# Cross-attention and top-2 expert layer on one core: tile order at both ends of attention and in the experts, and vector work moved to GpSimd

## What was changed

The order of the first tiles (loads, key and value groups, norms), the end of attention and the order of the expert tiles are changed; the second norm goes from VectorE to GpSimd, and so do the low parts of the last two experts, whose weights are loaded and split first. Idle matmuls (`keep_busy`) are added in several places, and the slot numbers for the gather are computed ahead of the tile counts.

```diff
-        HI_EARLY = [0, 0, 1, 1, 1, 1, 1, 0]
-        HI_LATE = 21
-        LO_EARLY = 9
-        LO_EACH = 3
-        START_IDLE, PLACE_IDLE, KEY_IDLE, ROUTE_IDLE, GATHER_IDLE = 7, 1, 1, 6, 10
+        EARLY_E = E - 2
+        SPLIT_ORDER = [*range(EARLY_E, E), *range(EARLY_E)]
+        SPLITS = [(e, c) for e in SPLIT_ORDER for c in range(PIECES)]
+        EARLY_SPLITS = PIECES * (E - EARLY_E)
+        HI_EARLY = [0, 1, 1, 1, 1, 1, 1, 5]
+        LO_COUNT = 1
+        LO_EARLY = 8
+        START_IDLE, PLACE_IDLE, VALS_IDLE, TAIL_IDLE, CHOICE_IDLE, ROUTE_IDLE, GATHER_IDLE, TURN_IDLE = 7, 1, 9, 3, 5, 14, 15, 3
+        def turned_rows(t):
+            return energy[:, 0, :] if t == NT - 1 else gate_bank[:]
+        def logits_of(t):
+            return (energy[:, 1, :] if t == NT - 1 else kv_bank if t == NT - 2 else small_bank)[:, 0:E]
...
+            sp.dma_start(res[:, 2:4, :], x_t[2:4].rearrange("t p d -> p t d")).then_inc(x_loaded[2], 16)
             sp.dma_start(ctx_sb[:, 2:NT, :], ctx_t[:, 2:NT, :]).then_inc(ctx_loaded[1], 16)
-            sp.dma_start(res[:, 2:NT, :], x_t[2:NT].rearrange("t p d -> p t d")).then_inc(x_loaded[2], 16)
+            sp.dma_start(res[:, 4:NT, :], x_t[4:NT].rearrange("t p d -> p t d")).then_inc(x_loaded[3], 16)
...
-            for e in range(E):
+            for e in SPLIT_ORDER:
                 sp.dma_start(w_raw[:, e, :, :], W_e[e].rearrange("(c p) h -> p c h", p=P)).then_inc(w_loaded[e], 16)
@@ gpsimd
+            def split_early_lo(i):
+                e, c = SPLITS[i]
+                pool.wait_ge(hi_split, i + 1)
+                pool.tensor_tensor(w_lo[:, e, c, :], w_raw[:, e, c, :], w_hi[:, e, c, :].bitcast(F32),
+                                   ALU.subtract).then_inc(early_lo_split, 1)
+            def norm2(t):
+                pool.wait_ge(rstd2_done, t + 1)
+                if t >= 2:
+                    pool.wait_ge(rows2_out[t % 2], 16 * (t // 2))
+                pool.tensor_scalar(xn2[:, t % 2, :], res[:, t, :], mv2[:, t, 0:1], rstd2[:, t, 0:1],
+                                   ALU.subtract, ALU.mult).then_inc(xn2_done, 1)
             for t in range(NT):
                 if t >= 1:
                     root2(t - 1)
                 if t + 3 < NT:
                     root1(t + 3)
+                if t >= 1:
+                    norm2(t - 1)
+                if t >= 3:
+                    split_early_lo(t - 3)
             root2(NT - 1)
+            norm2(NT - 1)
+            for i in range(NT - 3, EARLY_SPLITS):
+                split_early_lo(i)
@@ scalar
             kv_copy(0, slice(0, 2))
-            exps(0)
-            kv_copy(0, slice(2, 4))
-            kv_copy(1)
+            exps(0, lambda: kv_copy(0, slice(2, 4)))
+            norm1(2)
             exps(1)
-            kv_copy(2)
-            kv_copy(3)
-            norm1(2)
             for t in range(NT):
                 if 2 <= t + 1 < NT:
                     exps(t + 1)
+                if t in (1, 3):
+                    kv_copy((t + 3) // 2)
                 turned_copy(t)
+                if t + 3 < NT:
+                    norm1(t + 3)
                 split_hi(HI_EARLY[t])
                 if t >= 1:
                     gate_copy(t - 1)
-                if t + 3 < NT:
-                    norm1(t + 3)
             gate_copy(NT - 1)
-            split_hi(HI_LATE)
+            split_hi(PIECES * E)
...
             high_part(0)
+            high_part(1)
             for j in range(SLOT_TILES):
-                if j + 1 < SLOT_TILES:
-                    if_used(act, used, j + 1, lambda: high_part(j + 1))
-                split_hi(3)
+                if j + 2 < SLOT_TILES:
+                    if_used(act, used, j + 2, lambda: high_part(j + 2))
                 if_used(act, used, j, lambda: mean_part(j))
@@ vector
+            place_vs()
             row_max(0, 0)
+            row_max(0, 1)
             norm1(1)
-            row_max(0, 1)
-            place_vs()
...
+                if t == 0:
+                    kv_copy(1)
...
-                if before:
-                    norm2(t - 1)
...
-            split_lo(2)
             residual(NT - 1)
             stats_2(NT - 1)
...
-            norm2(NT - 1)
             decide(1)
...
             decide(2)
+            split_lo(LO_COUNT)
...
             left_of(0)
+            split_lo(1)
+            left_of(1)
+            split_lo(2)
             v.wait_ge(bias_loaded, 16 * 2)
             for j in range(SLOT_TILES):
-                if j + 1 < SLOT_TILES:
-                    if_used(v, used, j + 1, lambda: left_of(j + 1))
-                split_lo(LO_EACH)
                 if_used(v, used, j, lambda: add_bias(j))
+                split_lo(1)
+                if j + 2 < SLOT_TILES:
+                    if_used(v, used, j + 2, lambda: left_of(j + 2))
+                split_lo(2)
@@ tensor
             keys(0)
-            keep_busy(KEY_IDLE, idle_rows[:])
-            energies(0)
...
+            energies(0)
             vals(0)
+            keep_busy(VALS_IDLE, idle_rows[:])
+            energies(1)
             keys_values(1)
-            energies(1)
-            keys_values(2)
             skip(0)
             turn_probs(0)
-            keys_values(3)
-            gate_sum()
             energies(2)
             values(0)
+            keys_values(2)
+            gate_sum()
             for t in range(1, NT):
+                if t == NT - 1:
+                    gate_logits(t - 2)
                 turn_probs(t)
-                if t == NT - 1:
-                    gate_turn(t - 1)
                 skip(t)
-                if t == NT - 1:
-                    values(t)
-                if t >= 2:
-                    gate_logits(t - 2)
                 if t + 2 < NT:
                     energies(t + 2)
+                if 2 <= t < NT - 1:
+                    gate_logits(t - 2)
                 if t < NT - 1:
                     gate_turn(t - 1)
-                    values(t)
+                values(t)
+                if t == 2:
+                    keys_values(3)
+            gate_turn(NT - 2)
+            keep_busy(TAIL_IDLE, idle_rows[:])
+            gate_turn(NT - 1)
             gate_logits(NT - 2)
-            gate_turn(NT - 1)
             gate_logits(NT - 1)
+            keep_busy(CHOICE_IDLE, idle_rows[:])
...
             def multiply(j):
                 e = pe.value_load(exp_i[0:1, j:j + 1], min_val=0, max_val=E - 1)
                 if j < E:
-                    pe.wait_ge(hi_split, PIECES * (j + 1))
+                    pe.wait_ge(hi_split, PIECES * E)
...
-                    if wp is w_lo and j < E:
+                    if wp is w_lo and j < EARLY_E:
                         pe.wait_ge(lo_split, PIECES * (j + 1))
+                    elif wp is w_lo and j == EARLY_E:
+                        pe.wait_ge(early_lo_split, EARLY_SPLITS)
...
             turn(0)
+            keep_busy(TURN_IDLE, idle_rows[:], energy[:, 1, :])
             for j in range(SLOT_TILES):
                 if j + 1 < SLOT_TILES:
                     if_used(pe, used, j + 1, lambda: turn(j + 1))
+                if j == 0:
+                    keep_busy(TURN_IDLE, idle_rows[:], energy[:, 1, :])
                 if_used(pe, used, j, lambda: multiply(j))
```

More of the change, by code:

```diff
@@ L102, in build_xattn_moe @@
         stats2 = sb("stats2", [P, 2, 6])
-        mv2 = sb("mv2", [P, 2, 2])
+        mv2 = sb("mv2", [P, NT, 2])
         rstd2 = sb("rstd2", [P, NT, 1])
@@ L174, in build_xattn_moe @@
         count_bank = kv_bank
-        x_loaded = [sem("x_loaded0"), sem("x_loaded1"), sem("x_loaded_rest")]
+        x_loaded = [sem("x_loaded0"), sem("x_loaded1"), sem("x_loaded_pair"), sem("x_loaded_rest")]
         ctx_loaded = [sem("ctx_loaded0"), sem("ctx_loaded_rest")]
@@ L239, in build_xattn_moe @@
         lo_split = sem("lo_split")
+        early_lo_split = sem("early_lo_split")
         vector_step = sem("vector_step")
@@ L282, in if_used @@
                     work()
+        def turned_rows(t):
+            return energy[:, 0, :] if t == NT - 1 else gate_bank[:]
+        def logits_of(t):
+            return (energy[:, 1, :] if t == NT - 1 else kv_bank if t == NT - 2 else small_bank)[:, 0:E]
         def x_ready(eng, t):
-            eng.wait_ge(x_loaded[min(t, 2)], 16)
+            eng.wait_ge(x_loaded[t if t < 2 else 2 if t < 4 else 3], 16)
         @block.sync
@@ L367, in root2 @@
                 pool.wait_ge(aggr2_done, t + 1)
-                pool.tensor_scalar(mv2[:, t % 2, 1:2], mv2[:, t % 2, 1:2], EPS, None, ALU.add).then_inc(eps2_done, 1)
+                pool.tensor_scalar(mv2[:, t, 1:2], mv2[:, t, 1:2], EPS, None, ALU.add).then_inc(eps2_done, 1)
                 pool.wait_ge(eps2_done, t + 1)
-                pool.tensor_tensor(rstd2[:, t, :], mv2[:, t % 2, 1:2], power[:], ALU.pow).then_inc(rstd2_done, 1)
+                pool.tensor_tensor(rstd2[:, t, :], mv2[:, t, 1:2], power[:], ALU.pow).then_inc(rstd2_done, 1)
             root1(0)
@@ L444, in kv_copy @@
```

(88 more changed lines are left out.)

## The program it belongs to

```python
# x (16, 64, 512), ctx (16, 64, 128); Wq, Wk, Wv, Wskip (64, 64)
# W_gate (512, 8), W_e (8, 512, 512), b_e (8, 512)
def _layernorm(x, axis=-1, eps=1e-05):
    m = jnp.mean(x, axis=axis, keepdims=True)
    v = jnp.var(x, axis=axis, keepdims=True)
    return (x - m) / jnp.sqrt(v + eps)

def _L0_xattn_ref(pcd_up, pcd_down, Wq, Wk, Wv, Wskip):
    q = jnp.einsum('oc,bcn->bon', Wq, pcd_up)
    k = jnp.einsum('oc,bcm->bom', Wk, pcd_down)
    v = jnp.einsum('oc,bcm->bom', Wv, pcd_down)
    energy = jnp.einsum('bcn,bcm->bnm', q, k) / jnp.sqrt(64.)
    attention = jax.nn.softmax(energy, axis=-1)
    x = jnp.einsum('bnm,bcm->bcn', attention, v)
    return jnp.einsum('oc,bcn->bon', Wskip, pcd_up) + x

def _L0_ffn_ref(x, W_gate, b_gate, W_e, b_e):
    _, top_idx = jax.lax.top_k(x @ W_gate + b_gate, 2)
    y_all = jax.nn.relu(jnp.einsum('bsd,edh->bseh', x, W_e) + b_e)
    y = jnp.take_along_axis(y_all, top_idx[..., None], axis=2)
    return y.mean(axis=2)

x = x + _L0_xattn_ref(_layernorm(x), ctx, Wq, Wk, Wv, Wskip)
x = x + _L0_ffn_ref(_layernorm(x), W_gate, b_gate, W_e, b_e)
```

## Baseline

| | |
|---|---|
| measured time, median of 3 | 182.27 us (181.4 to 184.48) |
| the profiled execution, its own time | 181.71 us |
| its span in the profile | 179.8 us |
| TensorE busy | 140.3 us (78%) |
| VectorE busy | 108.9 us (61%) |
| ScalarE busy | 82.5 us (46%) |
| GpSimd busy | 74.2 us (41%) |
| 40 to 50 us (attention), busy of 10 us | TensorE 8.83, VectorE 9.36, ScalarE 9.15, GpSimd 4.81 |
| 80 to 90 us (slots), busy of 10 us | TensorE 7.68, VectorE 8.94, granted clock 0.66 |
| 110 to 120 us (experts), busy of 10 us | TensorE 5.36, VectorE 7.14, granted clock 1.00 |
| 140 to 150 us (experts), busy of 10 us | TensorE 10.00, VectorE 4.57, granted clock 1.00 |

### One profiled run, no edit

How to read it: one execution, slowest core, us unless ns; L and a number is a source line. 1 busy time by engine, 2 the same in 40 slices (tenths; PEclk the granted TensorE clock), 3 DMA queues, 4 the chain that set the end, 5 groups by cost and what they waited for, 6 DMA issues and landing times.

```text
span 179.8 us, 2913 instructions
## 1 busy us (share of the span) xinstructions
PE 140.3 (78%) x761; PEld 96.2 (53%) x761; DVE 108.9 (61%) x259; ACT 82.5 (46%) x237; POOL 74.2 (41%) x101
## 2 busy tenths in 40 slices
PE   6749789998899985558879987718599999999300
PEld 1537374475456544514268655516488888888200
DVE  2355619999998877699897677771444434444100
ACT  3071768788989930994065222222033242432200
POOL 6402202356321110100777866652547855545420
PEclk9855979999999999576599999987999999999955
DMA  4899999923112219620366776666438897675770
GB/s 113 234 358 384 387 387 388 363 107 117 62 68 107 109 71 312 227 104 0 82 192 190 132 153 128 118 119 117 51 71 148 162 162 114 66 98 73 85 96 2
DMA packets 14625, 28.13 MB, mean 156 GB/s; under 512 B 2320, under 2 KB 3344, under 8 KB 14480
## 3 DMA queue, kind: packets, MB, share of 16 engines
q0 software_dynamic: 4480, 10.49, 33.3%
q1 hardware_dynamic: 9568, 16.78, 26.4%
q10 hardware_dynamic: 560, 0.66, 1.4%
HBM read 18.49 MB, written 9.44 MB: 155 GB/s over the span
## 4 chain that ended last, share of the span: by engine, by line
PE 42%; DVE 31%; issue 8%; ACT 8%; POOL 2%; DMA 2%; DVEq 1%; POOLq 0%; SPq 0%; another core or an unknown queue 0%; ACTq 0%
PE energy L987 23%; DVE w_lo L661 8%; PE energy L858 5%; ACT probs L461 3%; PE turned L969 3%; PE bank L885 3%; DVE ysb L792 3%; DVE negmax L560 3%; ACT xgT_hi L514 2%; DVE res L575 2%; PE bank L909 2%; DMA w_small<-in_L_xattn_Wq_dram 2%; DVE lo_hot L762 2%; DVE stats L580 2%; DVE probs L570 2%
## 5 line engine op out<-in xcount | busy, mean ns | idle before, releaser
L411 POOL DMA_INDIRECT out_dram<-ysb,scatter_i x20 | 32.0, 1602 | 27.5 <-ACT ysb L521 17.4
L521 ACT ACTIVATE ysb<-ysb 128x512 f32<-128x512 f32 x20 | 12.6, 631 | 52.9 <-DVE ysb L792 52.9
L987 PE MATMUL energy<-w_lo,xgT_hi 128*128 x80 | 22.9, 409 | 8.8 <-DVE w_lo L661 8.7
L391 POOL DMA_INDIRECT xg<-normed_rows,gather_i x20 | 20.7, 1036 | 19.1 <-DVE gather_i L773 13.3
L784 DVE TENSOR_TENSOR xgT_lo<-turned,xgT_hi 128x512 fp32r<-128x512 f32 x20 | 13.7, 690 | 21.1 <-ACT xgT_hi L514 21.1
L461 ACT ACTIVATE probs<-energy,negmax 128x128 f32<-128x128 f32 x64 | 22.5, 380 | 6.4 <-DVE negmax L560 6.4
L987 PE MATMUL energy<-w_hi,xgT_hi 128*128 x80 | 23.4, 414 | 1.1 <-ACT xgT_hi L514 0.9
L987 PEld LDWEIGHTS energy<-w_lo,xgT_hi 128*128 128x128 f32 x80 | 15.1, 194 | 14.0 <-issue 10.9
L792 DVE TENSOR_TENSOR ysb<-energy,b_rep 128x512 f32<-128x512 f32 x20 | 13.8, 690 | 14.4 <-PE energy L987 14.0
L987 PE MATMUL energy<-w_hi,xgT_lo 128*128 x80 | 21.9, 397 | 0.0
L661 DVE TENSOR_TENSOR w_lo<-w_raw,w_hi 128x512 fp32r<-128x512 f32 x32 | 20.2, 686 | 0.7 <-issue 0.7
(11 more groups left out here) (112 smaller groups left out, 199.2 us busy)
## 6 DMA issues: line engine op xcount, KB each, us to landing
w_raw<-in_L_ffn_W_e_dram SPq DMA_DIRECT2D x8, 1024.0 KB, 13.7
out_dram<-res SPq DMA_DIRECT2D x8, 256.0 KB, 2.0
normed_rows<-xn SPq DMA_DIRECT2D x8, 256.0 KB, 2.2
res<-in_x_dram SPq DMA_DIRECT2D x1, 1536.0 KB, 10.0
b_rep<-in_L_ffn_b_e_dram SPq DMA_DIRECT2D x1, 1536.0 KB, 6.7
res<-in_x_dram ACTq DMA_DIRECT2D x2, 256.0 KB, 3.5
b_rep<-in_L_ffn_b_e_dram SPq DMA_DIRECT2D x1, 512.0 KB, 3.7
ctx_sb<-in_ctx_dram SPq DMA_DIRECT2D x1, 384.0 KB, 5.2
```

The lines of the kernel that those rows point to most:

```text
L391: pool.indirect_dma_start(xg[:, j % NX, :], None, rows2, bass.IndirectOffsetOnAxis(gather_i[:, j:j + 1], 0)).then_inc(gathered[j % NX], 16)
L411: pool.indirect_dma_start(out, bass.IndirectOffsetOnAxis(scatter_i[:, j:j + 1], 0), ysb[:, j % NG, :], None, bounds_check=TOKENS + P - 1, ...
L987: mm = pe.matmul(y, xp[:, j % 2, c * P:(c + 1) * P], wp[:, bass.ds(e, 1), c, :].rearrange("p b h -> p (b h)"), start=(wp is w_hi and xp is ...
```

## A guess before measuring

It took TensorE, VectorE and ScalarE, 88 to 94% busy, to bound attention, and TensorE with stalls for VectorE's low parts the experts. 4 + 2 + 2.5 + 0.5 + 9.5 = 18.5 us less: 182.3 becomes 163.8 us, range 158.5 to 171.

## Timing with the edit

Faster: a run takes 4.7% less time than it did.

| | before | changed |
|---|---|---|
| median | 182.33 us (10 runs, 180.86 to 185.75) | 175.35 us (10 runs, 172.18 to 179.07) |
| ratio | | 0.953 (0.947 to 0.959) |
| the profiled execution, its own time | 181.71 us | 175.46 us |
| its span | 179.8 us | 173.7 us |
| TensorE busy | 78% | 83% |

By the medians the kernel became 7.0 us faster (3.8%), where 18.5 us were forecast; the time lies above the range. The ratio says 4.7%, because ratios here are taken from the faster executions alone, some executions of most kernels here lying over 1.5% above the fastest of the same kernel.

The account below looks back on a forecast made before the run.

Parts of the forecast that it names:

- first tiles: Start of the kernel: tile 2's energies near 20 us instead of 24.63, by reordered loads, norm and groups; 4 us less.
- gathers: Gathers before the experts: start about 1 us earlier, extra idle matmuls may give it back; 0.5 us less.
- experts: Expert tiles: fewer TensorE stalls as eight of 32 low parts go to GpSimd and left parts come earlier; 9.5 us less.
- Middle of attention: Attention tiles: second norm off VectorE shortens each of seven tiles by 0.3 us; 2 us less.
- End of attention: Tile 7's residual: no longer behind tile 5's logits and two low parts; 2.5 us less.
- the 11.9 us of stalls: Expert tiles before the change: time from 156.1 us, at 3.19 us a tile, to TensorE's end at 168.0, for VectorE's low parts.
- The doubt about GpSimd: Attention tiles: GpSimd gets two 128x512 operations per tile, unpriced by any row; at half of 3.3 us each they fit.
- The way to a slower kernel: Attention: each GpSimd operation takes 3.3 us, a tile 9.1 instead of 6, the kernel 186 us; slower had chance 0.02.

## Review

### Why the prediction was wrong

The forecast was 18.5 us less, 163.8 us; the kernel took 175.35 instead of 182.33, about 7 us less. The side was right, and three terms (first tiles, gathers, experts) came near their size; those for the attention tiles and their end missed, and one stage that it held unchanged became longer.

**Main cause.** The change gains 15.5 us where it was forecast to (4.7 in the first tiles, 10.3 in the experts, 0.5 at the gathers) and loses 9.2 us in between, where a gain of 4.5 us was forecast. What takes most of it is three faults of order ahead of the experts: ScalarE's norm comes too early in its stream, tile 5's gate logits stand ahead of tile 7's probabilities on TensorE, and GpSimd's last three low parts run beside VectorE's choice of experts. A kernel with just these three undone took 166.39 us beside 174.35 us of the changed one on the same chip, 0.902 of the kernel before, and the forecast is 0.898 of it. In its trace one piece is still missing: from tile 0's to tile 6's residual it took 38.9 us, where the forecast has 33.6.

**First tiles: right.** Forecast 4 us, measured 4.7 to tile 0's residual, and 5.9 in a second trace of the same kernel: tile 2's energies at 19.3 us (about 20 forecast) instead of 24.6. No run undoes one of the moves here, so which of them gives it is not known.

**Middle of attention: wrong, +4.7 instead of -2 us.** The forecast saw that VectorE loses the norm and took 0.3 us off each of seven tiles. ScalarE's side of the same diff was not followed: its norm of tile t+3 was moved ahead of the high part and the gate copy. For tile 4 its shift is not there yet (VectorE's statistics and GpSimd's roots come first), so ScalarE stands 1.97 us, tile 3's exponentials start late, and TensorE stands 2.05 us before tile 4's energies. Then the granted clock is 0.50, 1.2 GHz, from 33 to 39 us, and tile 2 takes 10.4 us instead of 5.7, which is the whole 4.7 us; of the other tiles, 1 and 6 are 0.7 and 0.6 us shorter than before and 3 to 5 together 1.3 us longer. With the norm put back behind the gate copy the gap was 1.04 us, the clock 1.00, and tile 2's residual 3.8 us earlier, 1.0 by the gap and 2.9 by the clock. The Trainium skill, in TensorE: Matmul & The Clock Gate, Part 1: The HAM clock gate, has these same two levels of a clock that falls after idleness and returns after work; the traces show both, with 0.50 behind a gap of 2.05 us and 1.00 behind one of 1.04 at this place.

The 0.3 us a tile did not come in tiles 3 to 5 either. ScalarE's own work of a middle tile is 2.8 us from the first to the last exponential, 1.1 for the copies, 0.8, 0.6 and 0.6 for norm, high part and gate copy, 5.9 us, which is what a tile took before, so VectorE's relief had next to nothing to give. With the second norm back on VectorE, tile 4 took 6.22 us beside 6.21; only in tile 1, at 5.72 beside 5.00, had the relief given something without a low part in the way. That tiles 3 to 5 became longer has another side: with ScalarE's norm put back they took 6.9 us each, with ScalarE waiting up to 1.34 us for TensorE's gate turn, the transposition of a residual for the gate. Before the change that turn followed the energies at once, and the waits were 0.85 and 0.67 us; now the gate logits (1.06 us) stand between. No run puts them back, so that this is the cause is argued and not shown.

**End of attention: wrong, +1.3 instead of -2.5 us.** The forecast took VectorE's low parts and the logits of tile 5 out of the way of the last residual, and that they are. But the logits of tile 5 went ahead of the turning of tile 7's probabilities on TensorE, and they need VectorE to have used those of tile 4, which stands behind tile 6's residual and statistics. TensorE stood 2.42 us, the turning took 1.76 us at the lower clock, and the residual came at 71.36 us. With these logits alone put behind the skip product it came at 67.65 us, 4.0 us after tile 6's, where the forecast had 6.25 - 2.5 = 3.75. In one execution (that of the kernel with three low parts on VectorE) the clock stayed whole behind the same wait, and the residual came 6.0 us after tile 6's: so the order costs 1.9 us and the clock, where it falls, 1.6. The size of the term was right, and the new wait on TensorE was not looked at.

**From the last residual to the count: not in the sum, +3.2 us.** GpSimd's last three low parts fall into the one stretch where VectorE's tiny operations are all that TensorE waits for. They took 1.36, 1.12 and 1.35 us, beside 0.23, 0.16 and 0.32 before; with these three low parts made by VectorE later, they took 0.23, 0.16 and 0.31 us and the stage took 5.9 instead of 8.7 us, at no cost in the expert tiles (64.9 beside 65.8 us). Each of the three slow ones is about as long as one low part on GpSimd (1.27 us). The Trainium skill, in SBUF — State Buffer, Who interferes with whom, says that a VectorE instruction with two inputs in SBUF contends with a GpSimd one that reads SBUF, and that the first to start holds their shared ports for its whole instruction. The traces agree for the low parts. They differ for the norm, which reads SBUF too: two such VectorE operations took 0.24 us in the midst of it, and 0.64 us where they came 0.2 us after its start. They never waited for its whole 2.10 us, and there the measurement decides.

**Gathers and experts: right in sum.** 0.5 and 9.5 us were forecast, 0.5 and 10.3 measured. VectorE left the chain at 115 us instead of 128. Inside the expert term the sizes were off and partly cancel, so how near the sum came is in part luck: of the 11.9 us of stalls the forecast let 2.5 remain, and about 0.1 remained, since 19 tiles at 3.22 us behind the first result at 100.31 us end at 161.5 and TensorE ended at 161.63; but the first result came 4.5 instead of 3.5 us behind the first product, and a tile took 3.22 instead of 3.19 us. No run separates the low parts given to GpSimd from the left parts made two ahead. Three of those eight low parts cost nothing there when VectorE made them again, so at least these did not have to move. No run takes the added idle matmuls away, so what they give or cost is open.

**The doubt about GpSimd: the wrong worry.** The way to a slower kernel was to be that each of its two large operations takes 3.3 us. Its norm takes 2.10 us and its low part 1.27 us, 3.4 together, close to the 3.3 in all at which the forecast let them fit beside a tile, and they do. Putting the second norm back on VectorE made the kernel 179.95 us, slower, and left ScalarE's waits for the shift as they were (4.7 beside 4.4 us). What GpSimd's work cost was not its own time but VectorE's at the wrong moment: 2.9 us before the count.

The range, 158.5 to 171, was too narrow above. It held no case in which one of the reordered streams waits for an engine further back.

### What to carry to other kernels

When a diff moves an instruction ahead in one engine's stream, follow what it waits for to the end of that chain before you count the gain: here two such moves each made TensorE stand for over 2 us, and the half clock that followed cost 2.9 us more in the one place and 1.6 in the other (1.76 and 1.97 us for the turning and the skip product, beside 1.09 and 1.08). In one execution that second wait was not followed by the half clock, so count the wait as sure and the clock as a risk. Work moved to an idle GpSimd is cheap in the middle of a stage and dear beside a serial chain of small VectorE operations, so ask what VectorE does at each moment when it runs. Taking 0.55 us a tile from one of three engines that are all near 90% busy did not shorten the middle tiles here (6.21 us beside 6.22 in tile 4), so look first at what the other two have to do in a tile.

### What the runs showed of the hardware

- A gap of 1.04 us on TensorE left the clock at 1.00; gaps of 1.66 and 2.05 us at the same place were followed by stretches at 0.72 and 0.50 in the six us from 33 to 39, and four groups of matmuls took 6.8 instead of 3.9 us at 0.50.
- The length of a gap does not settle the clock behind it: behind a wait of 2.41 to 2.42 us before the last tile's turning, the turning and the skip product took 3.7 to 3.8 us together in three executions and 2.1 us in a fourth.
- Two-input VectorE operations of 128x1 or 128x16 took 1.1 to 1.4 us beside GpSimd's two-input subtraction of 128x512 (1.27 us), but 0.24 to 0.37 us for a pair in the midst of its norm of the same size (2.10 us), whose other inputs are one number per partition; a pair that began within 0.2 us of the norm's start took 0.4 us longer than alone (0.64 beside 0.24, and 0.81 beside 0.36).
- VectorE's own norm of 128x512, 0.55 us alone, took 1.48 us three times and 1.05 us once where it met a GpSimd subtraction.
- GpSimd needs 2.10 us for the norm that VectorE makes in 0.55, and 1.27 us for the subtraction that VectorE makes in 0.69.
